# Recurrence stage: input projections as three fp16 products of split weights and inputs

### What is the reference?

```python
x = x + _layernorm(_L0_attn_ref(_layernorm(x), ...))       # this stage
...
norm = jnp.sqrt(jnp.mean(jnp.square(x), axis=-1, keepdims=True) + EPS)
xn = x * (rms_w / norm)
a = sigmoid(einsum('bld,nd->bln', xn, A_w) + A_b)
b = einsum('bld,nd->bln', xn, B_w)
c = silu(einsum('bld,nd->bln', xn, Ca_w)) * einsum('bld,nd->bln', xn, Cb_w)
d = sigmoid(einsum('bld,nd->bln', xn, D_w))
u = d * b
h[t] = a[t] * h[t-1] + u[t]                                # associative_scan
out = einsum('bln,dn->bld', c * h, out_w) + out_b
return out + x
```

### What was edited?

The RMS weight times 256 (`vws`) scales the projection weights instead of the turned inputs. The scaled weights are split once into an fp16 part (ScalarE) and the fp16 rest (VectorE), the turned inputs likewise from the banks. Each fp32 matmul becomes three fp16 ones: high x high, high x low, low x high. Consumers divide by 256, in the scale of the activation or in a second multiplication of the same VectorE instruction. `F16`, `WS` and `PARTS` were further down in the file and move up. The split of the weights on VectorE is placed between the variance and the reciprocal of the input norm.

```diff
@@ -19,6 +19,12 @@
 NT = T // P
 KC = D // P
 LN_EPS = 1e-5
+F16 = mybir.dt.float16
+
+
+
+WS = 256.0
+PARTS = ((0, 0), (0, 1), (1, 0))
 
 
 class Pools:
@@ -48,9 +54,9 @@
 
 
 
-    def __init__(self, nc, m, tag, x, ident, xT, xh, banks, rms=False, col_scale=None):
+    def __init__(self, nc, m, tag, x, ident, xT, xh, banks, rms=False, split=False):
         self.nc, self.x, self.ident, self.xT, self.xh, self.banks = nc, x, ident, xT, xh, banks
-        self.rms, self.col_scale = rms, col_scale
+        self.rms, self.split = rms, split
         self.st = m.sb(f"{tag}_st", [P, NT, 6])
         self.mv = m.sb(f"{tag}_mv", [P, NT, 2])
         self.ve = m.sb(f"{tag}_ve", [P, NT])
@@ -77,6 +83,8 @@
             v.bn_aggr(out=self.mv[:, i, :], in_=self.st[:, i, :]).then_inc(self.stats, 1)
         dve.wait_ge(self.stats, 2 * NT)
         v.tensor_scalar(self.ve[:, :], self.mv[:, :, 1], LN_EPS, None, ALU.add).then_inc(self.stats, 1)
+        if more is not None:
+            more()
         dve.wait_ge(self.rooted, 1)
         v.reciprocal(self.rstd[:, :], self.sd[:, :]).then_inc(self.stats, 1)
         dve.wait_ge(self.stats, 2 * NT + 2)
@@ -110,15 +118,18 @@
     def _keep(self, eng, e, g, kc):
 
         eng.wait_ge(self.turned, g + 1)
+        if self.split:
+            for k in range(KC):
+                src, hi = self.banks[2 * (g % 2) + k][:, :], self.xT[:, 0, k, g * 512:(g + 1) * 512]
+                if kc == 0:
+                    e.activation(hi, src, ACT.Identity).then_inc(self.kept[0], 1)
+                else:
+                    eng.wait_ge(self.kept[0], KC * g + k + 1)
+                    e.tensor_tensor(self.xT[:, 1, k, g * 512:(g + 1) * 512], src, hi,
+                                    ALU.subtract).then_inc(self.kept[1], 1)
+            return
         src, dst = self.banks[2 * (g % 2) + kc][:, :], self.xT[:, kc, g * 512:(g + 1) * 512]
-        if self.col_scale is not None:
-            s = self.col_scale[:, kc:kc + 1]
-            if kc == 0:
-                ins = e.activation(dst, src, ACT.Identity, scale=s)
-            else:
-                ins = e.tensor_scalar(dst, src, s, None, ALU.mult)
-        else:
-            ins = e.activation(dst, src, ACT.Identity) if kc == 0 else e.tensor_copy(dst, src)
+        ins = e.activation(dst, src, ACT.Identity) if kc == 0 else e.tensor_copy(dst, src)
         ins.then_inc(self.kept[kc], 1)
 
     def scalar(self, act):
@@ -151,8 +162,7 @@
             else:
                 self.all_normed(pe, g + 1)
             if g >= 2:
-                pe.wait_ge(self.kept[0], g - 1)
-                pe.wait_ge(self.kept[1], g - 1)
+                self.done(pe, g - 1)
             for kc in range(KC):
                 for j in range(4):
                     mm = self.nc.tensor.transpose(self.banks[2 * (g % 2) + kc][:, j * P:(j + 1) * P],
@@ -161,8 +171,9 @@
 
     def done(self, eng, groups=NT // 4):
 
-        eng.wait_ge(self.kept[0], groups)
-        eng.wait_ge(self.kept[1], groups)
+        each = KC if self.split else 1
+        eng.wait_ge(self.kept[0], each * groups)
+        eng.wait_ge(self.kept[1], each * groups)
 
 
 class NormOut:
@@ -221,7 +232,9 @@
         wo = m.sb("ra_wo", [P, KC, D])
         vec = m.sb("ra_vec", [P, 2, KC])
         bias = m.sb("ra_bias", [P, D])
-        xT = m.sb("ra_xT", [P, KC, T])
+        wf = m.sb("ra_wf", [P, 2, KC, PROJ, D], F16)
+        vws = m.sb("ra_vws", [P, KC])
+        xs = m.sb("ra_xs", [P, 2, KC, T], F16)
         xh = m.sb("ra_xh", [P, NT, D])
         sig = m.sb("ra_sig", [P, 2, 3, L])
         u = m.sb("ra_u", [P, 2, L])
@@ -229,9 +242,12 @@
         sc = m.sb("ra_sc", [P, 2, L])
         yT = m.sb("ra_yT", [P, 2, KC, L])
         pj, po = banks[0:5], banks[5:7]
-        nin = NormIn(nc, m, "ra_in", x, ident, xT, xh, banks[0:4], rms=True, col_scale=vec[:, 0, :])
+        nin = NormIn(nc, m, "ra_in", x, ident, xs, xh, banks[0:4], rms=True, split=True)
         nout = NormOut(nc, m, "ra_out", x, xh)
         loaded = m.sem("ra_loaded")
+        w_scale = m.sem("ra_w_scale")
+        w_hi = m.sem("ra_w_hi")
+        w_lo = m.sem("ra_w_lo")
         projected = m.sem("ra_projected")
         squashed = m.sem("ra_squashed")
         gated = m.sem("ra_gated")
@@ -267,6 +283,9 @@
             for r in range(R):
                 b, c = r // KC, r % KC
                 nin.done(pe, b + 1) if r else nin.done(pe)
+                if r == 0:
+                    pe.wait_ge(w_hi, KC)
+                    pe.wait_ge(w_lo, KC)
                 for p in range(PROJ):
                     if r:
 
@@ -280,8 +299,10 @@
                         else:
                             pe.wait_ge(gated, 5 * (r - 1) + 4)
                     for kc in range(KC):
-                        mm = nc.tensor.matmul(pj[p][:, :], wi[:, kc, p, c * P:(c + 1) * P],
-                                              xT[:, kc, b * L:(b + 1) * L], start=kc == 0, stop=kc == KC - 1)
+                        for i, (pw, px) in enumerate(PARTS):
+                            mm = nc.tensor.matmul(pj[p][:, :], wf[:, pw, kc, p, c * P:(c + 1) * P],
+                                                  xs[:, px, kc, b * L:(b + 1) * L],
+                                                  start=kc == 0 and i == 0, stop=kc == KC - 1 and i == 2)
                     mm.then_inc(projected, 1)
                 if r % KC == KC - 1 and b >= 1:
                     outputs(b - 1)
@@ -290,25 +311,38 @@
         @block.scalar
         def _(act):
             act.wait_ge(loaded, 64)
+            act.wait_ge(w_scale, 1)
+            for kc in range(KC):
+                nc.scalar.activation(wf[:, 0, kc, :, :], wi[:, kc, :, :], ACT.Identity,
+                                     scale=vws[:, kc:kc + 1]).then_inc(w_hi, 1)
             nin.scalar(act)
             for r in range(R):
                 c = r % KC
                 if r >= 2:
                     act.wait_ge(gated, 5 * (r - 1))
                 act.wait_ge(projected, PROJ * r + 1)
-                nc.scalar.activation(sig[:, r % 2, 0, :], pj[0][:, :], ACT.Sigmoid,
+                nc.scalar.activation(sig[:, r % 2, 0, :], pj[0][:, :], ACT.Sigmoid, scale=1.0 / WS,
                                      bias=vec[:, 1, c:c + 1]).then_inc(squashed, 1)
                 act.wait_ge(projected, PROJ * r + 2)
-                nc.scalar.activation(sig[:, r % 2, 1, :], pj[1][:, :], ACT.Sigmoid).then_inc(squashed, 1)
+                nc.scalar.activation(sig[:, r % 2, 1, :], pj[1][:, :], ACT.Sigmoid, scale=1.0 / WS).then_inc(squashed, 1)
                 act.wait_ge(projected, PROJ * r + 4)
-                nc.scalar.activation(sig[:, r % 2, 2, :], pj[3][:, :], ACT.Sigmoid).then_inc(squashed, 1)
+                nc.scalar.activation(sig[:, r % 2, 2, :], pj[3][:, :], ACT.Sigmoid, scale=1.0 / WS).then_inc(squashed, 1)
             nout.scalar(act)
 
         @block.vector
         def _(dve):
             dve.wait_ge(loaded, 64)
-            nin.vector(dve)
             v = nc.vector
+            v.tensor_scalar(vws[:, :], vec[:, 0, :], WS, None, ALU.mult).then_inc(w_scale, 1)
+
+            def split_w():
+                dve.wait_ge(w_scale, 1)
+                for kc in range(KC):
+                    dve.wait_ge(w_hi, kc + 1)
+                    v.scalar_tensor_tensor(out=wf[:, 1, kc, :, :], in0=wi[:, kc, :, :], scalar=vws[:, kc:kc + 1],
+                                           in1=wf[:, 0, kc, :, :], op0=ALU.mult, op1=ALU.subtract).then_inc(w_lo, 1)
+
+            nin.vector(dve, split_w)
 
             def outputs(b):
                 for j in range(L // P):
@@ -322,14 +356,17 @@
                 b, c, q = r // KC, r % KC, r % 2
                 dve.wait_ge(squashed, 3 * r + 2)
                 dve.wait_ge(projected, PROJ * r + 3)
-                v.tensor_tensor(u[:, q, :], pj[2][:, :], sig[:, q, 1, :], ALU.mult).then_inc(gated, 1)
+                v.scalar_tensor_tensor(out=u[:, q, :], in0=pj[2][:, :], scalar=1.0 / WS, in1=sig[:, q, 1, :],
+                                       op0=ALU.mult, op1=ALU.mult).then_inc(gated, 1)
                 dve.wait_ge(gated, 5 * r + 1)
                 v.tensor_tensor_scan(h[:, q, :], sig[:, q, 0, :], u[:, q, :], 0.0, ALU.mult, ALU.add).then_inc(gated, 1)
                 dve.wait_ge(squashed, 3 * r + 3)
-                v.tensor_tensor(sc[:, q, :], pj[3][:, :], sig[:, q, 2, :], ALU.mult).then_inc(gated, 1)
+                v.scalar_tensor_tensor(out=sc[:, q, :], in0=pj[3][:, :], scalar=1.0 / WS, in1=sig[:, q, 2, :],
+                                       op0=ALU.mult, op1=ALU.mult).then_inc(gated, 1)
                 dve.wait_ge(projected, PROJ * r + 5)
                 dve.wait_ge(gated, 5 * r + 3)
-                v.tensor_tensor(sc[:, q, :], pj[4][:, :], sc[:, q, :], ALU.mult).then_inc(gated, 1)
+                v.scalar_tensor_tensor(out=sc[:, q, :], in0=pj[4][:, :], scalar=1.0 / WS, in1=sc[:, q, :],
+                                       op0=ALU.mult, op1=ALU.mult).then_inc(gated, 1)
```

(3 more changed lines are left out.)

### Where does the old version spend its time?

One profiled execution on the slowest core, in us unless ns is written; L12 is line 12 of the kernel. 1 busy time (PEld: TensorE's weight loads), 2 busy tenths in 40 slices (PEclk: granted clock), 3 DMA queues, 4 the chain that ended last, 5 costly groups with the idle time before them and its releaser, 6 DMA issues. The chain is left out here.

```text
span 2643.1 us, 96669 instructions
## 1 busy us (share of the span) xinstructions
PE 2301.5 (87%) x38362; PEld 1719.4 (65%) x38362; DVE 1664.2 (63%) x4410; ACT 1417.4 (54%) x3266; POOL 1168.1 (44%) x1478
## 2 busy tenths in 40 slices
PE   4969786699999999998999999899989999996696
PEld 2435464577777767777777777677777777775364
DVE  4673355476767667776777677676767766776512
ACT  1142213466656666665666666666656665664312
POOL 0002002455555556655565555555555655562100
PEclk9979898699999999999999999999999999997798
DMA  1054830000000000000000000000000000000100
GB/s 59 0 180 122 262 84 16 12 11 8 11 5 11 5 11 5 11 13 5 11 5 11 5 11 5 11 5 13 11 5 11 5 12 5 11 5 1 49 1 32
DMA packets 23886, 69.73 MB, mean 26 GB/s; under 512 B 6850, under 2 KB 16291, under 8 KB 19491
## 3 DMA queue, kind: packets, MB, share of 16 engines
q1 hardware_dynamic: 22690, 60.89, 7.6%
q0 software_dynamic: 768, 2.62, 0.3%
HBM read 58.78 MB, written 4.72 MB: 24 GB/s over the span
## 5 line engine op out<-in xcount | busy, mean ns | idle before, releaser
L1827 POOL TENSOR_TENSOR da_kqP<-da_kqP,da_dec 128x512 f32<-128x512 f32 x449 | 530.8, 1182 | 653.4 <-PE bank L1217 562.4
L1399 DVE SCALAR_TENSOR_TENSOR da_y<-bank,da_hc,da_y 128x511 f32<-128x511 f32 (+2 forms) x585 | 433.6, 741 | 12.0 <-ACT da_y L1621 5.0
L1172 PE MATMUL bank<-da_xs,da_w 128*128 128x512 f16 x1170 | 329.3, 393 | 0.0
L1448 DVE TENSOR_TENSOR da_AT<-bank,da_mask 128x128 f32<-128x128 f32 x385 | 112.1, 291 | 337.4 <-PE bank L1217 312.7
L1252 PE MATMUL bank<-da_MTs,da_Yf 64*64 64x32 f32 x6144 | 256.2, 222 | 75.5 <-ACT da_Yf L1674 61.1
L1830 POOL TENSOR_TENSOR da_kQ<-da_kQ,da_dec 128x256 f32<-128x256 f32 x449 | 306.5, 683 | 0.0
L1252 PEld LDWEIGHTS bank<-da_MTs,da_Yf 64*64 64x64 f32 x6144 | 221.2, 136 | 105.7 <-issue 95.9
L1674 ACT ACTIVATE da_Yf<-bank 128x128 f32<-128x128 f32 x384 | 107.8, 281 | 252.9 <-PE bank L1239 252.7
L1703 ACT ACTIVATE da_U<-bank 128x128 f32<-128x128 f32 x260 | 72.2, 278 | 293.1 <-PE bank L1279 289.6
L1239 PEld LDWEIGHTS bank<-da_M,da_AT 64*64 64x64 f32 x5120 | 177.7, 136 | 78.7 <-issue 55.6
L1239 PE MATMUL bank<-da_M,da_AT 64*64 64x32 f32 x5120 | 213.2, 224 | 0.0
(11 more groups left out here) (298 smaller groups left out, 4794.0 us busy)
## 6 DMA issues: line engine op xcount, KB each, us to landing
ex_wgu<-in_ex_wgu SPq DMA_DIRECT2D x16, 1408.0 KB
ex_wd<-in_ex_wd SPq DMA_DIRECT2D x16, 704.0 KB
da_w_raw<-in_da_w SPq DMA_DIRECT2D x17, 512.0 KB, 3.4
da_wo_raw<-in_da_wo SPq DMA_DIRECT2D x17, 128.0 KB, 2.2
x<-in_x SPq DMA_DIRECT2D x1, 2048.0 KB, 8.1
ex_tab<-ex_xh SPq DMA_DIRECT2D x1, 2048.0 KB, 10.3
ff_w_raw<-in_ff_w SPq DMA_DIRECT2D x1, 2048.0 KB, 9.3
out_x<-x SPq DMA_DIRECT2D x1, 2048.0 KB, 7.5
```

The source lines that it names most:

```text
L1172: mm = mmul(out, w[:, pw, r, :], src[:, px, c, b * L:(b + 1) * L], start=i == 0 and (s >= 3 or c == 0), stop=i == 2 and (s >= 3 or c == KC ...
L1399: v.scalar_tensor_tensor(out=y[:, s, k:L], in0=pj[s][:, 0:L - k], scalar=hc[:, s * TAPS + 3 - k:s * TAPS + 4 - k], in1=y[:, s, k:L], op0=A ...
L1827: g.tensor_tensor(r, r, f[:, :, 0].unsqueeze(1).unsqueeze(3).to_broadcast([P, 2, nb, w_]), ALU.mult).then_inc(scaled, 1)
```

### What were the times without the change?

| what | value |
|---|---|
| time, median of 3 runs (lowest to highest) | 2655.03 us (2652.38 to 2658.73) |
| the profiled execution: its time / its span | 2645.11 us / 2643.1 us |
| mean granted TensorE clock | 0.944 |
| TensorE busy over the span | 2301.5 us (87%) |
| recurrence: first projection starts, from the start of the span | 42.11 us |
| recurrence: last round's gating ends (yT) | 121.5 us |
| next stage starts | 145 us |
| 60 to 70 us: TensorE / VectorE / ScalarE busy, clock | 10.00 / 5.01 / 1.88 of 10 us, 1.00 |
| 30 to 40 us: the same | 6.05 / 9.42 / 2.06 of 10 us, 1.00 |
| 130 to 140 us: the same | 0.00 / 8.52 / 4.63 of 10 us, 0.51 |

### What happened to the run time?

New time over old: 0.9928, so faster.

The changed kernel took 2637.66 us (median of 4 runs, 2632.68 to 2643.26), the kernel before 2656.11 us beside it (median of 4); the ratio is 0.9928 with an interval of 0.9901 to 0.9955. In ten later runs it took 2637.23 us against 2654.31 us, ratio 0.9924 (0.9900 to 0.9948). So the change gains 17 to 20 us.

The account below looks back on a forecast made before the run. TensorE was taken to bound the span from 42 to 120 us. Gain of 18.3 us on the projections less 4.1 us of preparation gave 14 us less, 2641 us, 8 times in 10 between 2634 and 2649 us.

Parts of the forecast that it names:

- The products: Input projections on TensorE: 240 fp16 products at 0.218 us, 52.3 us, replace 70.6 us of fp32 ones, gaining 18.3 us.
- The slow case: Projections: TensorE at half the clock during half the fp16 products, 78 us, kernel 2666 us; slower by over 0.2%: 0.03.
- milder form: Projections: fp16 products take 0.281 us each, as in the delta stage, leaving the kernel at 2656 us.
- TensorE stays the bound: Projection rounds: TensorE needs about 6.5 us per round, still more than VectorE's work, so no new wait opens.
- The price ahead of the first projection: Before the first projection, where VectorE sets the pace: splits, extra subtractions and a longer chain cost 4.1 us together.
- VectorE's split of the weights: Input norm: two instructions, 3.05 us, of which 1.62 us fill the wait for the root, so 1.4 us more.
- the scaling of the RMS weight: Ahead of the first projection: raises the cost of the weight split from 1.4 us to 1.6 us.
- The second subtraction for each group of inputs: Before the last turn: two subtractions of 0.69 us replace one 0.75 us store, for two groups, 1.3 us more.
- the longer chain after that turn: After the last turn: ScalarE's store and both subtractions in sequence, about 2.1 us instead of 0.9 us, 1.2 us more.
- The output norm and the later stages only shift.: Everything after the projections: starts at another time but is otherwise unchanged, with no gain or loss counted in the sum.

Follow-up runs that it names:

- the filled-up one: Kernel before plus 40 fp32 products of 8 columns into an unused bank, no preparation: 2650.82 us against 2660.37 us for the kernel before beside it, ratio 0.9967.

### Why was the prediction right?

The sign and the size were right: forecast 2641 us within 2634 to 2649, measured 2637.66 us. The main cause is the one forecast: three fp16 products occupy TensorE, which bounds this stage, for less time than one fp32 product. Matmul time of the input projections fell from 70.6 to 54.1 us, 4.0 us of preparation came on top, and the stage became 12.4 us shorter in the first traces and 12.9 us in the second. That is 12 to 13 of the 17 to 20 us measured; the rest was not forecast. With the preparation kept and fp32 products put back the kernel took 2674.7 us, 20 us more than the kernel before: the preparation brings nothing by itself. When tiny products gave this fp32 kernel as many TensorE instructions as the changed one has, it still took 2657.7 us, 20 us more than the changed kernel. Its stage was 26.2 us longer than the changed one's: 9.5 us of that came with the tiny products, and 16.7 us with the fp32 products, close to the difference in matmul time (71.7 us in the fp32 kernel against 54.1 us, 17.6 us).

**The products.** Forecast: 240 products at 0.218 us, 52.3 us, a gain of 18.3 us. Measured: 54.1 us, a gain of 16.5 us. The forecast gain was 1.8 us too large. The first ten products took 0.41 us each, nearly twice the 0.216 us of one round's thirty in 6.5 us; the forecast left such a start out for the fp16 products, but compared them with the 70.6 us of the fp32 ones, which had it too: there the first projection was ready 3.4 us after its start, later ones every 1.7 us. That is about half the rate, which would fit the lower of the two clock levels, but the granted clock reads 1.00 in every microsecond from 40 to 50 us, so no row shows a lower clock; TensorE had been idle for 2.24 us ahead of these products (0.94 us in the kernel before). The slow case that the forecast priced, half the clock during half of the fp16 products and 2666 us, did not come: from 50 to 110 us the granted clock was 1.00 and TensorE busy for 9.75 to 10.00 of every 10 us. Nor did its milder form, the 0.281 us of a product in the delta stage; that is no figure of a low clock either, as the granted clock there was 0.96 on the mean before. In the steady state an fp32 product takes 0.859 us (ten of them make the 8.59 us from one round to the next), an fp16 one 0.216 us: a ratio of 4.0, so three for one save a quarter. The Trainium skill, page "FP8 and Floating Point Precision", section "TensorE Precision Notes", says that true fp32 makes four passes through the array; the trace agrees with it by this ratio.

**TensorE stays the bound.** Forecast and held: from 60 to 70 us it is busy for 10.00 of 10 us with VectorE at 6.34. With the third product left out the stage ended at 118.4 us, 14.8 us earlier than the 133.2 us of the changed kernel (the mean of its two traces).

**The price ahead of the first projection.** Forecast 4.1 us, measured 4.0 us (46.10 instead of 42.11 us). Each part held to within 0.4 us. VectorE's split of the weights took 3.02 us in place of a wait of 1.62 us, and the reciprocal behind it started 1.2 us later (forecast 1.6 us with the scaling of the RMS weight, which delayed nothing: the statistics of the norm start at 16.7 us in both traces). The second subtraction for each group of inputs put the last turn another 1.5 us later (forecast 1.3 us), and the longer chain after that turn added 1.3 us (forecast 1.2 us).

**"The output norm and the later stages only shift."** This step failed for the later stages. With the stage 12.4 to 12.9 us shorter, the time measured fell by 17 to 20 us. The later stages changed in two ways against each other, and no instruction of theirs was edited. The sizes below are the medians of the timed runs less the traced length of the first stage, each uncertain by some 8 us:

- With 160 more TensorE instructions ahead of them they were faster. With 40 tiny products (80 matmuls and 80 weight loads in the trace) written to an unused bank, the kernel before ran in 0.9967 of its time (0.9945 to 0.9990), though its first stage became 8.4 us longer: 18 us less behind it. In the kernel with preparation and fp32 products, and in the one with two fp16 products, the same number of added instructions took 26 and 24 us off the later stages. A part of it is seen: in the delta stage TensorE runs a loop, and at each of its seven returns it stopped twice (2.94 and 1.35 us at the first) with fewer instructions ahead and once (3.19 us) with more. All its waits for nothing that the profile shows, most of them at these returns, fell from 34.6 to 28.2 us in the delta stage by the tiny products alone, and to 26.1 us in the changed kernel.
- The kernels with the preparation are slower there: with fp32 products, and TensorE's instructions as many as before, 16 us more behind the first stage. With the larger number of instructions it is 2 to 7 us more by the medians, and 8 to 14 us more when the kernel before with its tiny products is counted against the kernel before that ran beside it; the scatter of the runs hardly separates either from nothing. One thing that came with the preparation is a slower GpSimd instruction in the delta stage (723 instead of 683 ns on the mean, 449 times): once in each of the 16 passes of GpSimd's loop it took 2.05 us, and TensorE waited for it 57 instead of 41 times, 31.6 instead of 12.5 us.

Together the stages behind came out 4.5 us faster by the medians of the later runs. So 12.6 us of those 17 us are the fp16 products less their preparation; the remaining 4.5 us lie in stages that were not edited, and are within the uncertainty. That the time came so near the forecast is partly luck: the two effects nearly cancelled. In the kernel with two products they did not, and a stage 15 us shorter than that of the changed kernel ended as a kernel 8 us slower.

What stays open: why 160 more instructions help, beyond the 6 to 12 us of unexplained waits, most of them at the loop's returns; whether it is their number or the place of the loop that counts; what of the preparation slows the GpSimd instruction; and why the expert stage takes 290 to 298 us in all five traces of kernels with the larger count and 278 to 283 us in the four others. In the traced executions this outweighs or cancels the gain of the delta stage: behind the first stage the changed kernel took 2506 to 2509 us there and the kernel before 2498 to 2500 us. The traced executions of the former took 3 to 19 us more than the medians of their kernels, those of the latter 6 to 13 us less, so the timed runs can't have had all of this difference. That the longer expert stage is a property of traced executions is only argued.

### What carries over to other kernels?

Three fp16 products for one fp32 product took a quarter off TensorE's time here, and it counted because TensorE bounds the stage; set the splits that lie ahead of the first product against it, here 4.0 us against 16.5 us. A change in the number of unrolled instructions ahead of a loop can move the time of what follows: here, with one such number tried, by about 20 us of 2500, more than the edit itself. To judge such an edit, read the edited stage in the trace, and compare variants with equal instruction counts on every engine before the whole time is put down to the mechanism.

### What did the runs show of the hardware?

**TensorE stopped at each return of its loop, and 160 instructions ahead changed how often.** In the delta stage TensorE waited for nothing that the profile shows once or twice at each of the seven returns of its loop. 160 TensorE instructions more, ahead of the loop, took away the 11.6 us of the second stop and added 5 us to the first. The page's DMA queues of the changed kernel (packets, MB, share) show instructions being fetched while the kernel runs:

```profile
q8 instruction: 334, 5.47, 0.9%
...
q14 instruction: 19, 0.16, 0.0%
```

For the first queue the kernel before has 333 packets with 5.46 MB, and 5.47 MB / 334 is 16.4 kB for one packet. The Trainium skill, page "Runtime: NRT & Kernel Launch", section "Instruction fetch mechanics", says that an engine's instruction memory is refilled in blocks of 16 KiB, or 256 instructions, and that a taken branch out of the blocks held stalls until the target is fetched. The packet size of that queue agrees with it, and so does the place of the stops, 2.3 to 4.1 us for the first one at each return of the loop. That 160 instructions shift the loop against such blocks, so that one block less is waited for, no run here shows.

**A second instruction queue goes with the preparation, not with the count.** The other queue has 94 or 95 packets (0.77 MB) in the three traces without the preparation, the filled-up one included, and 19 (0.16 MB) in the six with it. Between 430 and 2440 us it has 85 packets before and 10 after. The kernels where it is nearly silent in the delta stage are those whose GpSimd instruction takes 2.05 us once per pass of the loop; that one is the cause of the other is not shown.

**TensorE's first projections ran at half the rate.** In both kernels: the first ten fp16 products, after 2.24 us idle, took 4.11 us, and 28 later ones 6.21 us; of the fp32 ones the first projection was ready after 3.4 us and later ones every 1.7 us. The row of the granted clock read 1.00 throughout.

**Longer executions mostly have a lower mean granted clock.** Over 29 runs of the kernel before it went from 2640.48 us at 0.946 to 2668.28 us at 0.938, with exceptions (2654.31 us at 0.939); which of the two leads to the other is not shown. Four to ten runs of one kernel spread over 0.2 to 1%, so a single traced execution says little about a difference of 20 us.
